# A sorted mixture layer without the barriers around it, with late weights in a ring of a whole super

### What is the reference?

```python
# token mixer of the third pair (c2 in the kernel)
dots = einsum('bcp,bcq->bpq', xf, xf)
sim = square(relu(dots / denom))
out = einsum('bpq,boq->bop', sim, einsum('oc,bcq->boq', W, xf) + bias)
...
# mixture of the third pair (top in the kernel)
probs = softmax(einsum('bsd,de->bse', x, gate_w) + gate_b)
top_probs, top_idx = top_k(probs, 2)
top_probs = top_probs / sum(top_probs)
hidden = silu(einsum('bsd,edh->bseh', x, w1)) * einsum('bsd,edh->bseh', x, w2)
expert_out = einsum('bseh,eho->bseo', hidden, w3)
return einsum('bseo,bse->bso', expert_out, dispatch)
...
# token mixer of the fourth pair (c3 in the kernel)
x_norm = norm(x.reshape(b, -1), axis=1)
s = maximum(einsum('bnc,bcm->bnm', x_1, x_2), 0.0) ** 2      # x_1, x_2: x / x_norm
t = relu(batch_norm(einsum('oc,bchw->bohw', conv_w, x) + conv_b))
y = einsum('bnm,bmc->bnc', s, tr)
```

### What was edited?

The barriers in front of and behind the third mixture go; at the barrier in front of c2, TensorE issues five filler matmuls before it waits, and three in each of c2's three placings. The late weights get sixteen places that are used once per super; all of a super's late weights are fetched together, behind the stores and rows of the super before. The dense inputs get five places of their own, are asked for in one go behind the first store of the second super, and are weighed in steps of the second and third super. The next super's rows are asked for ahead of the write of the dense weights. The adds of gathered rows are cut into four pieces and moved to earlier steps, GpSimd takes over two of the norms of c3, and the Gram products of the first supers move to the end of the mixture. GpSimd normalises the third super's tokens ahead of the first super's second half of scatters.

```diff
@@ -1690,16 +1689,15 @@
         centre(sb)
         norm(sb, 0)
         norm(sb, 1)
-    pool.drain().then_inc(s.part_done, 1)
     scale, normalise, scatter = top_pool_routing(pool, m, s)
     last_scale, _, _ = ffn_pool_norm(pool, m, s, 2)
     normalise(0)
     normalise(1)
     scatter(0, 0)
+    normalise(2)
     scatter(0, 1)
-    normalise(2)
+    last_scale(SPARSE)
     scatter(1, 0)
-    last_scale(SPARSE)
     scatter(1, 1)
 
...
@@ -1735,6 +1734,8 @@
 
     def place(sb):
 
+        pe.wait_ge(s.r_below, sb + 1)
+        keep_warm(pe, m, 7, 3)
         pe.wait_ge(s.r_mask, sb + 1)
...
+def late(n):
+
+    k = n % 8 - 4
+    return k, 32 * USES_BEFORE[2][k] + 64 * (n // 8 + 1)
 
 
 def top_sync(sp, nc, m, s, d):
     G = GROUPS[2]
 
-    def fetch(sb, pairs):
-
-        for pr in pairs:
-            u = 8 * sb + pr
-            if u >= SLOTS:
-                before = u - SLOTS
-                sp.wait_ge(s.g_y, 8 * (before // 8) + 4 + before % 8 // 2 + 1)
-            for tile in (16 + 2 * pr, 17 + 2 * pr):
-                k, landed, _ = late(sb, tile)
-                e = experts[sb][tile - 16]
-                sp.dma_start(m.wlate[:, k, :], m.w123[bass.ds(e, 1)].rearrange("e h c -> (e h) c")).then_inc(s.f_slot[landed], 16)
+    def fetch(sb):
+
+        for tile in range(16, SLOT_TILES):
+            if sb and tile % 4 == 0:
+                sp.wait_ge(s.g_y, 8 * (sb - 1) + tile // 4 + 1)
+            e = experts[sb][tile - 16]
+            sp.dma_start(m.wlate[tile - 16], m.w123[bass.ds(e, 1)].rearrange("e h c -> (e h) c"))\
+                .then_inc(s.f_slot[tile // 4 - 4], 16)
 
     def known(sb):
...
             sp.wait_ge(s.f_cwo, 16 * (TURNS_BEFORE[2] + SUPERS))
-        if k > 1:
-            sp.wait_ge(s.f_h2, 4 * (k - 1))
         for half in range(2):
-            rows_of = m.rows[2, SPARSE, half * G + 4 * k:half * G + 4 * k + 4].rearrange("e n -> (e n)")
-            sp.dma_start(m.share[k % 2][half * C:half * C + C, :, :].rearrange("p u n -> p (u n)"),
-                         rows_of.partition_broadcast(C)).then_inc(s.shared[k % 2], 16)
+            rows_of = m.rows[2, SPARSE, half * G + first:half * G + first + n].rearrange("e n -> (e n)")
+            sp.dma_start(m.shares_in[k][half * C:half * C + C, :], rows_of.partition_broadcast(C))\
+                .then_inc(s.shared[min(k, 1)], 16)
 
     experts = {}
     sp.wait_ge(s.scratch_made, SCRATCH)
     experts[0] = known(0)
-    fetch(0, range(SLOTS))
+    fetch(0)
     for q in range(3):
         rows(q)
+    experts[1] = known(1)
...
-        for g in range(8):
-            q = 4 * sb + g // 2
-            if g % 2 == 1:
-                if g < 7:
-                    store(q)
-                if g == 1:
-                    rows(4 * sb + 3)
-                    if sb == 0:
-                        experts[1] = known(1)
-                elif g == 5:
-                    fetch(sb, (6, 7))
-            if sb == 1 and g in (2, 4):
-                share(g // 2 - 1)
-            if sb + 1 < SPARSE and g == 6:
-                fetch(sb + 1, (0, 1))
-            if sb + 1 < SPARSE and g == 7:
-                fetch(sb + 1, (2, 3))
-        store(4 * sb + 3)
+        store(4 * sb)
+        rows(4 * sb + 3)
+        if sb == 1:
+            for k in range(len(SHARES)):
+                share(k)
+        for q in range(1, 4):
+            store(4 * sb + q)
         if sb + 1 < SPARSE:
+            for k in range(4, 7):
+                rows(4 * sb + k)
             if sb == 0:
                 write()
-            for k in range(3):
-                rows(4 * sb + 4 + k)
-            fetch(sb + 1, (4, 5))
+            fetch(sb + 1)
             if sb == 0:
                 experts[2] = known(2)
-    share(2)
-    share(3)
 
 
 def sparse_steps(sb):
...
@@ -2015,17 +1999,17 @@
         pe.wait_ge(s.g_xs, n + 1)
         if n > 1:
             pe.wait_ge(s.g_hid, n - 1)
+        if n % 8 >= 4:
+            k, count = late(n)
+            pe.wait_ge(s.f_slot[k], count)
         for i in range(4):
             tile = 4 * (n % 8) + i
             if tile == SLOT_TILES - 1:
...
@@ -2068,10 +2052,10 @@
         product(n, w["up"], 4 * (n % 2), m.xT[:, SPARSE, :], s.f_hps)
 
     def second(n):
-        pe.wait_ge(s.f_xs, n // 4 + 1)
+        pe.wait_ge(s.f_xs, min(n // 4, 2) + 1)
         if n:
             pe.wait_ge(s.f_hw, d0 + 2 * n)
-        product(n, w["up2"], 2, m.share[n // 4 % 2][:, n % 4, :], s.f_h2)
+        product(n, w["up2"], 2, m.share[n], s.f_h2)
 
     def weighed(n):
         pe.wait_ge(s.f_hw, d0 + 2 * n + 2)
...
+
     def first_also(n):
-        if n == 4:
+        if n == 3:
             turn_tokens(SPARSE)
-        elif n == 6:
+        elif n == 5:
             router_logits(SPARSE)
 
+    pe.wait_ge(s.c2_xf, IMAGES)
+    pe.wait_ge(s.c2_tx, IMAGES)
+    pe.wait_ge(s.c2_least, IMAGES)
+    pe.wait_ge(s.c2_added, IMAGES)
     sparse(0, first_also)
     turn_weights(SPARSE)
     sparse(1, lambda n: None)
@@ -2109,10 +2099,12 @@
     pe.wait_ge(s.f_hw, d0 + 2 * FRONT)
     sparse(2, lambda n: None)
     dense(LAST_UNITS, 24)
+    gram(0)
     pe.wait_ge(s.f_yt, y0 + 1)
     for t in range(TQ):
-        ins = pe.transpose(m.ps[:, 6, t * P:(t + 1) * P], m.yT[:, t * P:(t + 1) * P], m.ident[:])
+        ins = pe.transpose(m.ps[:, 4, t * P:(t + 1) * P], m.yT[:, t * P:(t + 1) * P], m.ident[:])
     ins.then_inc(s.f_bps, 1)
+    gram(1)
 
 
 def top_act(act, nc, m, s):
...
@@ -2206,9 +2198,13 @@
             also(n)
 
     def scale_inputs(k):
-        dve.wait_ge(s.shared[k % 2], 32 * (k // 2 + 1))
-        x = m.share[k % 2]
-        dve.tensor_tensor(x, x, bcast(m.xT[:, SPARSE, :].unsqueeze(1), [P, 4, 512]), ALU.mult).then_inc(s.f_xs, 1)
+        if k == 0:
+            dve.wait_ge(s.f_xt, S0 + SUPERS)
+        dve.wait_ge(s.shared[min(k, 1)], 32 if k == 0 else 32 * (len(SHARES) - 1))
+        x = m.shares_in[k].rearrange("p (u n) -> p u n", n=512)
+        ins = dve.tensor_tensor(x, x, bcast(m.xT[:, SPARSE, :].unsqueeze(1), [P, SHARES[k], 512]), ALU.mult)
+        if k in (0, 1, len(SHARES) - 1):
+            ins.then_inc(s.f_xs, 1)
 
     def unit(n):
         dve.wait_ge(s.f_h2, n + 1)
@@ -2219,75 +2215,75 @@
             dve.tensor_tensor(m.hid[:, n % 3, half, :], m.silu[:, n % 2, half, :], m.ps[:, 2 + half, :], ALU.mult)\
                 .then_inc(s.f_hw, 1)
 
-    def add(sb):
-
-        dve.wait_ge(s.gathered[sb % 2], MOVED + 16 * 2 * ST * (sb // 2 + 1))
-        for k in range(2):
-            for t in range(ST):
-                x = m.X[:, sb * ST + t, :]
-                ins = dve.scalar_tensor_tensor(x, m.got[:, sb % 2, k * ST + t, :], m.probs[:, sb, k, t:t + 1], x, ALU.mult, ALU.add)
-            if k == 0:
-                o.then(ins)
-        ins.then_inc(s.top_added, 1)
-        dve.wait_ge(s.top_added, sb + 1)
+    def add(sb, part):
+
+        if part == 0:
+            dve.wait_ge(s.gathered[sb % 2], MOVED + 16 * 2 * ST * (sb // 2 + 1))
+        k = part // 2
+        for t in range(part % 2 * 4, part % 2 * 4 + 4):
+            x = m.X[:, sb * ST + t, :]
+            ins = dve.scalar_tensor_tensor(x, m.got[:, sb % 2, k * ST + t, :], m.probs[:, sb, k, t:t + 1], x, ALU.mult, ALU.add)
+        if part < 3:
+            o.then(ins)
+        else:
+            ins.then_inc(s.top_added, 1)
+            dve.wait_ge(s.top_added, sb + 1)
 
     def first_also(n):
         if n == 0:
             shares(SPARSE - 1)
-        elif n == 2:
+        elif n == 1:
             apply()
-        elif n == 6:
+        elif n == 5:
             rank(SPARSE)
             hits(SPARSE)
 
     def second_also(n):
         if n == 13:
-            dve.wait_ge(s.f_xt, S0 + SUPERS)
             scale_inputs(0)
-        elif n == 15:
+        elif n == 14:
             scale_inputs(1)
 
-    def last_also(n):
-        if n == 4:
-            add(0)
-        elif n == 5:
-            scale_inputs(2)
-        elif n == 6:
+    def third_also(n):
+        if n in (16, 17, 18):
+            scale_inputs(n - 14)
+        elif 19 <= n <= 22:
+            add(0, n - 19)
+        elif n == 23:
             stats(0)
             moments(0)
+
+    def last_also(n):
+        if 4 <= n <= 7:
+            add(1, n - 4)
+        elif n == 8:
+            stats(1)
         elif n == 9:
-            scale_inputs(3)
-        elif n == 10:
-            add(1)
-        elif n == 11:
-            norm(0)
-        elif n == 12:
-            stats(1)
             moments(1)
+        elif 11 <= n <= 14:
+            add(2, n - 11)
 
     sparse(0, first_also)
     combine(SPARSE)
     sparse(1, second_also)
     for n in FIRST_UNITS:
         unit(n)
-    sparse(2, lambda n: None)
+    sparse(2, third_also)
     for n in LAST_UNITS:
         unit(n)
         last_also(n)
-    add(2)
     stats(2)
     moments(2)
     x = m.X[:, SPARSE * ST:TILES, :].rearrange("p (h t) c -> p h t c", h=2)
     dve.wait_ge(s.f_bps, S0 + SUPERS)
```

(129 more changed lines are left out.)

### What did one profiled run look like?

How to read it: one execution, slowest core, us unless ns; L and a number is a source line. 1 busy time by engine, 2 the same in 40 slices (tenths; PEclk the granted TensorE clock), 3 DMA queues, 4 the chain that set the end, 5 groups by cost and what they waited for, 6 DMA issues and landing times.

```text
span 933.5 us, 16982 instructions
## 1 busy us (share of the span) xinstructions
PE 766.6 (82%) x5995; PEld 436.4 (47%) x5995; DVE 493.0 (53%) x1867; ACT 375.9 (40%) x696; POOL 413.8 (44%) x505
## 2 busy tenths in 40 slices
PE   5776699967899999888877988677797867988797
PEld 2323222325566666662214877566565216652231
DVE  5998856533354555544662487531331884344543
ACT  2001066623455555434442432333333222646563
POOL 2667366452333333313468347646050451106444
PEclk9999889989899999985787975687797987979998
DMA  9661023320000000002450021034713200002325
GB/s 181 103 184 63 11 94 112 102 62 1 2 1 2 3 2 2 2 1 81 119 164 5 2 61 56 31 100 125 215 45 90 62 14 2 1 1 91 94 92 136
DMA packets 58263, 58.77 MB, mean 63 GB/s; under 512 B 21712, under 2 KB 38372, under 8 KB 57668
## 3 DMA queue, kind: packets, MB, share of 16 engines
q1 hardware_dynamic: 54084, 53.49, 21.3%
q0 software_dynamic: 4096, 4.20, 1.9%
HBM read 48.29 MB, written 10.94 MB: 63 GB/s over the span
## 4 chain that ended last, share of the span: by engine, by line
PE 56%; DVE 18%; POOL 8%; issue 7%; ACT 6%; DMA 3%; POOLq 2%; SPq 1%; DVEq 0%; ACTq 0%
PE ps L706 7%; PE ps L711 6%; PE ps L1170 5%; PE ps L1078 4%; PE ps L2029 3%; PE ps L2062 3%; PE ps L2009 3%; DVE best L405 3%; DVE code L408 3%; PE ps L2043 3%; PE ps L1215 2%; PE ps L1165 2%; PE ps L1140 2%; POOL inrows L1886 2%; ACT work L796 1%
## 5 line engine op out<-in xcount | busy, mean ns | idle before, releaser
L796 ACT ACTIVATE work<-ps,b1t 128x512 f32<-128x512 f32 x160 | 100.3, 684 | 82.9 <-PE ps L706 82.7
L706 PE MATMUL ps<-xT,wall 64*128 64x512 f32 x320 | 101.9, 722 | 4.8 <-ACT work L796 2.2
L1037 POOL TENSOR_TENSOR work<-work 128x512 f32<-128x512 f32 x56 | 71.1, 1269 | 70.9 <-DVE work L936 69.4
L711 PE MATMUL ps<-work,down 128*64 128x512 f32 x320 | 91.8, 655 | 11.3 <-POOL work L1025 8.4
L936 DVE SCALAR_TENSOR_TENSOR work<-ps,b1t,cwb 128x512 f32<-128x512 f32 x64 | 47.9, 748 | 70.2 <-PE ps L711 51.3
L296 PE MATMUL ps<-mt,xf 128*128 128x512 f32 x128 | 65.8, 640 | 15.6 <-DVE code L408 14.9
L2299 POOL DMA_INDIRECT aq<-outrows,slot x48 | 47.3, 986 | 46.4 <-DMA outrows<-cwb 32.5
L706 PEld LDWEIGHTS ps<-xT,wall 64*128 64x128 f32 x320 | 27.5, 207 | 76.3 <-issue 71.4
L1358 DVE TENSOR_REDUCE maxr<-ps 128x4 f32<-128x640 f32 x32 | 26.3, 823 | 64.4 <-PE ps L1170 64.4
L2198 DVE TENSOR_TENSOR pt<-pt,ps 128x512 f32<-128x512 f32 x24 | 16.3, 687 | 77.4 <-ACT pt L2132 77.4
L1292 ACT ACTIVATE pt<-ps 128x864 f32<-128x864 f32 x32 | 28.5, 890 | 55.4 <-PE ps L1170 55.4
(11 more groups left out here) (318 smaller groups left out, 1712.7 us busy)
## 6 DMA issues: line engine op xcount, KB each, us to landing
cwb<-weight_rows SPq DMA_DIRECT2D x192, 128.0 KB, 3.1
vals<-w SPq DMA_DIRECT2D x48, 96.0 KB, 2.2
inrows<-maxes SPq DMA_DIRECT2D x3, 1024.0 KB, 8.1
cwb<-inrows SPq DMA_DIRECT2D x12, 256.0 KB, 3.8
outrows<-cwb SPq DMA_DIRECT2D x12, 256.0 KB, 2.4
wall<-in_L_ffn_w_dram SPq DMA_DIRECT2D x4, 512.0 KB
ak<-weight_rows SPq DMA_DIRECT2D x4, 512.0 KB, 6.8
mt<-weight_rows SPq DMA_DIRECT2D x4, 512.0 KB, 6.4
```

What stands on the lines that cost most here:

```text
L706: ins = pe.matmul(m.ps[:, bank + half, :], m.wall[r, at + g * P:at + (g + 1) * P], x[r, :], start=True, stop=True)
L711: ins = pe.matmul(m.ps[half * C:half * C + C, bank, :], m.down[l][:, n % G, :], m.hid[:, n % 3, half, :], start=start, stop=True, skip_gro ...
L796: act.activation(m.hid[:, n % 3, half, :], m.ps[:, 2 * (n % 2) + half, :], ACT.Gelu, bias=bias)\
L1037: pool.tensor_tensor(acc, acc, m.part[:, k % 2, :], ALU.add).then_inc(s.f_pw, 1)
```

### How long did it take before?

| what | value |
|---|---|
| device time, median of 3 runs | 931.4 us (930.37 to 936.73) |
| the profiled execution's own time | 935.37 us |
| its span in the trace | 933.5 us |
| TensorE matmuls busy | 766.6 us (82%) |
| VectorE, ScalarE, GpSimd busy | 493.0, 375.9, 413.8 us |
| share of TensorE in the chain that ended last | 56% |
| mean granted TensorE clock | 0.875 of full speed |

### Did it help?

The edit saved 3.0% of the run time.

The changed kernel takes 905.42 us (median of 4, 899.67 to 911.34) against 934.07 us (median of 4, 930.37 to 936.92) of the kernel before on the same chip: 0.970 of the time, 95% interval 0.961 to 0.978. That is about 29 us less; 37 us less was forecast. The profiled execution took 911.34 us and spans 909.5 us, the longest of the four.

The account below looks back on a forecast made before the run. TensorE was taken to set the pace in the sorted layer, with its waiting removable. The terms 12.8 + 6 + 7 + 14 - 3 gave about 37 us saved, so 894 us, range 881 to 909.

Parts of the forecast that it names:

- late weights: TensorE's waits for late expert weights in the sorted layer: asking a super ahead removes all 12.8 us.
- front barrier: Barrier before the layer: without it TensorE starts turns and ups while VectorE finishes slots, saving 6 of 7.5 us.
- earlier rows and router: From 621.6 to 637.2 us: rows asked for before the dense-weight write, router a step earlier; 7 us saved.
- end of the layer: Last gating to Gram products: adds, one norm, two thirds of products move under dense units; 14 of 21.7 us saved.
- 3 us for loads: 4 MB of dense inputs asked for at once take 17 us; VectorE waits before the first dense unit, 3 us lost.
- the case for the other side: 17 us of loads delay stores, third super's rows and weights; TensorE's clock falls in stalls: 940 us; chance of slower 0.03.

### Why the prediction held, and which term was mis-sized

**The outcome.** The time fell from 934.07 to 905.42 us, ratio 0.970 (0.961 to 0.978). The forecast was 894 us, 881 to 909, from gains of 12.8 us (late weights), 6 us (front barrier), 7 us (earlier rows and router) and 14 us (end of the layer), less 3 us for loads. The main cause is that waits of TensorE went: those for late weights (weights of experts known only at run time), and those at the end of the layer. The sixteen late-weight places that hold a whole super, put alone into the kernel before, give 18.6 us (914.14 against 932.7 us, ratio 0.980, 0.975 to 0.985); the end of the layer, from the last gating to the last Gram products, went from 21.7 to 8.1 us.

**Late weights, 12.8 us: right, and too small.** The prediction took away all of TensorE's three waits for late weights, since their sixteen places now hold a whole super (eight tiles of 128 tokens). With this part alone put into the kernel before, all three are gone; of the other waits only that for VectorE's routing grew, from 2.7 to 4.4 us. The waits also had a price in clock: behind the first of them the router's eight products took 1.91 us, without it 1.08 us. With this part alone the three supers were 17.6 us shorter together.

**Front barrier, 6 us: right at its place, not seen in the whole.** The prediction let TensorE start the layer while VectorE still finished the mixer in front, and took 6 of the 7.5 us of waiting away. From the third placing in that mixer to the first down product it took 15.5 us before and 9.8 us after. But in the profiled execution the mixer in front, from its first tokens to the end of the third placing, took 85.1 instead of 78.2 us, with the clock at 0.59 in ten of them where it had been 0.89. So the layer's first product began at 592.8 us both times. The change also moves TensorE's filler matmuls ahead of the barrier in front of that mixer, and the sum put this at nothing. With the moved fillers the mixer took 85.1, 85.0, 85.0, 81.1 and 76.5 us in five kernels, with the old ones 78.2, 77.8 and 77.9 us in three. That makes them a likely cause, not a shown one: one kernel with them had the shortest mixer, and two of the three without them also lack the change's other edits there. With the front barrier put back alone the kernel took 907.63 us, with the old fillers put back 902.1 us, 3.3 us less than the changed kernel; neither difference is resolved.

**Earlier rows and router, 7 us: about twice too large.** The next super's rows are asked for earlier and the router runs a step sooner. With the 4.4 us of the late weights' wait in it, the first super was to lose 11.4 us; it went from 44.4 to 34.6 us, 9.8 us. The new places for late weights alone brought it to 38.1 us, so 3.5 us are left for the rest of the change there. TensorE's wait for the next super's rows, 5.0 us before, is still 3.5 us.

**End of the layer, 14 us: right at its place.** From the last gating to the last Gram products it is 13.6 us less. With the barrier behind the layer put back alone TensorE waited 8.0 us there instead of 1.9 us, so about 6 us are the barrier's, and by subtraction some 7.6 us the adds, norms and Gram products that now run under the dense units. Not all of it is kept: from the next mixer's tokens to the end of the program it took 152.0 us with that barrier put back and 155.4 us in the changed kernel (152.4 us before), and in the whole the kernel with the barrier took 907.2 us, not resolved from 905.42 us.

**The loads, 3 us lost: the step that failed.** The prediction said that the 4 MB take about what is left of the super and that VectorE waits for them. It named two stores behind them (three stand there in the program; two were issued while the loads ran), and priced them only in the case for the other side. They were the cost: the wait for them stands in all five traces with the loads ahead of the stores (11.2 to 12.6 us). The sixth store landed 19.8 us after its issue, ScalarE waited 14.0 us for it, and TensorE 12.6 us for ScalarE. VectorE's wait of 12.2 us ran at the same time and hid which one bound. With VectorE's weighing of these inputs moved behind the first dense units alone, TensorE still stood 12.4 us. With three of the four MB also behind the stores and the next rows, the second super took 27.8 us instead of 40.1 us, the third 28.1 instead of 25.8 us, and the kernel 893.66 us (ratio 0.956, 0.953 to 0.960), 11.8 us less than the changed kernel; part of that, 5.2 us in the profiled executions, lies in the shorter mixer in front. So the term was about 12 us, not 3, which is 9 us of error.

**What cancelled.** The whole gain fell short by 8 us (29 of 37). The profiled executions differ by 24.0 us, 13 us less than forecast. Against the forecast they lost 9 us by the loads, 6 us ahead of the first product of the layer, 3 us behind the layer and 2 us in the first super. They won 3 us more in the waits for late weights of the second and third super and 4 us more from the twelve last dense units to the next mixer's tokens (62.8 to 44.8 us, 18.0 us for the 14). So that the time lies inside the range is in part luck: errors of both signs stood against each other.

One way out was not tried, to issue the stores from another engine. The Trainium skill (DMA: Bandwidth & Descriptors, Issuing engines are not separate DMA queues) says that transfers of all engines run on the same 16 DMA engines and interleave there; by that, the stores would still share those engines with the load. Whether they would land sooner no run here shows.

### What carries over to other kernels?

Before issuing a large prefetch early, list what is queued behind it on the same queue and which buffer each of those transfers frees: a 256 KB store, 2.1 us with no load in front of it, took 19.8 us behind 4 MB and stopped ScalarE and TensorE. When two engines wait at the same time, taking away one wait shows which binds; the longest wait of the engine that you had in mind is not proof. Judge a removed barrier by the whole time too: 6 us saved at the place left 1.8 us between the medians, not resolved. A wait of TensorE costs more than its own length where the clock has fallen behind it, so price its removal a little above its length (12.8 us of waits gave 17.6 us here).

### What did the runs show of the hardware that was not expected?

- At the barrier behind the layer GpSimd's drain released the other engines 8.0 us after GpSimd's last instruction ended, in the kernel before and again with the barrier put back in the changed one. What it waits for was not tried.
- Two kernels with the same program on TensorE up to the layer, which differ only in loads and weighing behind it, took 76.5 and 85.1 us for the mixer in front, with the granted clock at 1.00 and 0.59 from 510 to 520 us. The slower one had waited 2.7 us for VectorE just before, the other 0.5 us. Times of the changed kernel spread over 12 us (899.67 to 911.34), those of the kernel with three of the four MB behind the stores over 2.6 us (892.3 to 894.86). No run here says why.
- With the loads moved behind the stores, filling the DMA engines beside the third super cost it little: 260 GB/s from 670 to 680 us, and 2.3 us on the super.
